# Largest gated value per token: one strided reduction, or absolute values and three unit-step maxima

## The chip, the cores and the metric

The kernel runs on one core of a Trainium2 chip. The metric is the device time of one execution in microseconds (us). Times are compared with the median of the runs shown; the profile is one execution, taken by the hardware profiler.

## The reference, cut to what matters

The network is a patch embedding with text tokens, then two layers of attention and feed-forward on 32 images of 69 tokens with 256 features. The change lies in the feed-forward part of layer 1, which quantizes its activations per token before each product:

```python
def act_quant(x):
    scale = 127.0 / jnp.clip(jnp.max(jnp.abs(x), axis=-1, keepdims=True), 1e-05)
    return jnp.clip(jnp.round(x * scale), -128, 127) / scale
def bit_linear(x, w):
    xq = x + jax.lax.stop_gradient(act_quant(x) - x)
    wq = w + jax.lax.stop_gradient(weight_quant(w) - w)
    return jnp.einsum('bsd,hd->bsh', xq, wq)
h = bit_linear(x, w1)
h = depthwise_conv1d(h.transpose(0, 2, 1), conv_w, conv_b)
h = h.transpose(0, 2, 1)
h = jax.nn.silu(h)
return bit_linear(h, w2)
```

The second `bit_linear` needs, for each token, the largest absolute value among its 1024 gated hidden values (the output of `silu`). That maximum is what the change computes in another way.

## The kernel before, in words

The 32 images are worked on as 16 pairs. Layer 1 is a software pipeline of 22 steps: in step s each engine runs its own list of stages, written out by hand (`body1` of each engine), and every stage works on the pair s minus the stage's lag. So six pairs are in flight, one in each stage. An engine takes its instructions strictly in the order of its list: a stage that waits for a semaphore holds everything behind it on that engine. Engines meet through semaphores and through eight PSUM banks whose readers are counted (`BANKS1` lists who uses a bank, with the lag of each).

The hidden values of a pair lie as 128 partitions x 8 chunks x 2 images x 69 tokens in float32 (1024 features are 8 chunks of 128 partitions; each row of 69 tokens is padded to 70). The tiles `hs`, `yc`, `z` and the two `taps` are cut out of one large SBUF tile named `w1`, which the profile prints as `w`.

What a pair passes through around the change, with the engine and the line:

- PE `spread_scale1` (lag 4, product at L1730) writes the per-token scale to bank d. Bank d also holds the output of two attention heads' sums (`attend0`, lag 2), so this product waits until VectorE's `norm_heads` for image 0 (L1280) has read bank d. ScalarE's `move_spread1` (L841) copies the scale to SBUF as `s1b`.
- PE `hidden_group` (L1764, four groups of two chunks), VectorE `scale_hidden` (L1190, four times), `left_tap` (L1201), `right_tap` (L1207), ScalarE `middle_tap` (L797), VectorE `add_left` (L1213) and `add_right` (L1219): the convolution, into `yc`.
- ScalarE `tanh` (L826), lag 5, then VectorE `gate_hidden` (L1226), lag 5, near the end of VectorE's list: `z` is now the gated value.
- VectorE `hidden_max` (L1232), lag 6, the first stage of VectorE's list: one reduction over the 8 chunks, of absolute values, read with the chunk index innermost (a stride of 140 elements), 1104 elements in and 138 out per partition, into `zmax`.
- PE `turn_max` (L1784), lag 5, transposes `zmax` into bank b; VectorE `z_max` (L1326) reduces over partitions; then `z_step`, `z_inverse`, `z_diagonal` (L1342), PE `spread_scale2`, VectorE `scale_gated` (L1238), ScalarE `round_up` (L803) and `round_down` (L810), PE `ffn_out` (L1794), VectorE `add_ffn` (L1255).

The end of VectorE's list and its start again, one step later, read: ..., `gate_hidden(s-5)`, `stats2(s-3)` (L937), `shift_scores(s-2, 3)` (L923), `row_sums(s-2, 0)`, `variance2`, `norm_heads(s-2, 0)` (L1280), `add_ffn(s-6)` (L1255); then `hidden_max(s-6)` (L1232), `stats1(s-1)` (L1273), `scale_hidden(s-5, 0)` and `(s-5, 1)` (L1190), `z_max(s-6)` (L1326), `variance1`, `z_step`, `scale_hidden(s-5, 2)`, ...

ScalarE's list around the change reads: ..., `move_quantized(s-4)` (L832, waits for a transpose on PE), `move_pt_g(s-2, 2)`, `move_pt_h(s-2, 2)`, `move_spread1(s-4)` (L841), `exp_scores(s-2, 3)` (L624), `norm2(s-3)` (L686), `move_k(s-1)`, `middle_tap`, ...

PE's list from the scale on reads: `spread_scale1(s-4)`, `keys`, `hidden_group` 0, `attend(s-2, 2)`, `hidden_group` 1, `turn_max(s-5)`, `hidden_group` 2, `turn_p(s-2, 3)`, `hidden_group` 3, `values(s-1)` (L1492, which waits until `z_max` has read bank b), `scores(s-1, 0)`, and in the next step `attend(s-3, 3)`, `scores(s-2, 1)` (L1502 and L1504, bank f), whose result VectorE's second `row_max` (L915) needs.

Of the kernel before, what the change touches and what calls it, by code (L numbers as in the profile page):

```python
# [22 lines left out]
ALU = mybir.AluOpType  # L23
ACT = mybir.ActivationFunctionType
X = mybir.AxisListType.X

B, T, D = 32, 69, 256
IMG = 37
PAIRS = B // 2
# [53 lines left out]
def live(s, lag, n):  # L83

    return not isinstance(s, int) or 0 <= s - lag < n
# [61 lines left out]
def program(nc, a, out):  # L147
    ctx = ExitStack()
    with ctx:
        def sb(name, shape, dt=F32):  # L150
            return ctx.enter_context(nc.sbuf_tensor(name, shape, dt))

        def sem(name):
# [32 lines left out]
        o_bias1 = sb("o_bias1", [T, D])  # L186
        wr = sb("wr", [128, KC, E])
        br = sb("br", [T, E])
        w1 = sb("w1", [128, E, KC, HID])
        w2 = sb("w2", [128, E, HC, D])  # L190

        b1 = sb("b1", [128, E, HC])
# [71 lines left out]
        ht = [t[:, 0:HID] for t in pt_t]  # L264
        xgt = [t[:].rearrange("p c b t -> p (c b t)")[:, 0:D] for t in (x2t, ot)]

        ffn = w1[:].rearrange("p e c n -> p (e c n)")
        NW = HFC * 2 * TP
        cut = lambda i: ffn[:, i * NW:(i + 1) * NW].rearrange("p (j b t) -> p j b t", j=HFC, b=2)
        hs, yc, z = cut(0), cut(1), cut(2)  # L270
        taps = [cut(4), cut(5)]
# [69 lines left out]
        v_rows_projected = sem("v_rows_projected")  # L341
        o_bias_made = sem("o_bias_made")
        FN = ("quant_chain quantized scale1_made diag1_made spread1_made hidden_made conv_mid left_made right_made conv_added tanh_made "
              "z_made zmax_made max_turned diag2_chain diag2_made scale2_made spread2_made z_rounded z_int ffn_made out_stored").split()
        F = {n: sem(f"ffn_{n}") for n in FN}

        block = ctx.enter_context(nc.Block())
# [256 lines left out]
        def _(act):  # L604
# [195 lines left out]
            def round_up(p):  # L800
# [2 lines left out]
                act.activation(z[:, :, :, 0:T], z[:, :, :, 0:T], ACT.Identity,  # L803
                               bias=cf[:, CF.at("rounding")][:, 0:1]).then_inc(F["z_rounded"], 1)

            def round_down(p):

                act.wait_ge(F["z_rounded"], p + 1)
                wait(act, F["ffn_made"], p)
                act.activation(zb[:, :, :, 0:T], z[:, :, :, 0:T], ACT.Identity,  # L810
                               bias=cf[:, CF.at("rounding")][:, 1:2]).then_inc(F["z_int"], 1)
# [24 lines left out]
            def move_spread1(p):  # L836

                act.wait_ge(F["spread1_made"], p + 1)
                if p > 0:
                    act.wait_ge(BK["c"], read_after(order, "c", "hidden3", p - 1))  # L840
                act.activation(s1b[:], spread_cols[0].rearrange("p (b t) -> p b t", b=2), ACT.Copy).then_inc(BK["d"], 1)  # L841
# [5 lines left out]
            def body1(s):  # L847
                if live(s, 2, PAIRS):
                    exp_scores(s - 2, 1)
                    move_pt_h(s - 2, 0)  # L850
                    move_pt_g(s - 2, 0)
                    move_v(S, BK, s - 2)
                if live(s, 6, PAIRS):
                    round_up(s - 6)
                if live(s, 3, PAIRS):
                    move_ot(S, BK, s - 3, 1)
                if live(s, 2, PAIRS):
                    move_pt_h(s - 2, 1)
                if live(s, 6, PAIRS):
                    round_down(s - 6)  # L860
                if live(s, 2, PAIRS):
                    move_pt_g(s - 2, 1)
                if live(s, 5, PAIRS):
                    tanh(s - 5)
                if live(s, 2, PAIRS):
                    exp_scores(s - 2, 2)
                if live(s, 1, PAIRS):
                    move_q(S, BK, s - 1, 1)
                if live(s, 0, PAIRS):
                    scale_results(s)  # L870
                if live(s, 4, PAIRS):
                    move_quantized(s - 4)
                if live(s, 2, PAIRS):
                    move_pt_g(s - 2, 2)
                    move_pt_h(s - 2, 2)
                if live(s, 4, PAIRS):
                    move_spread1(s - 4)
                if live(s, 2, PAIRS):
                    exp_scores(s - 2, 3)
                if live(s, 3, PAIRS):  # L880
                    norm2(s - 3)
                if live(s, 1, PAIRS):
                    move_k(S, BK, s - 1, 1)
                if live(s, 4, PAIRS):
                    middle_tap(s - 4, 0)
                    middle_tap(s - 4, 1)
                if live(s, 2, PAIRS):
                    move_pt_g(s - 2, 3)
                    move_pt_h(s - 2, 3)
                if live(s, 4, PAIRS):  # L890
                    middle_tap(s - 4, 2)
                if live(s, 0, PAIRS):
                    norm1(s)
                if live(s, 4, PAIRS):
                    middle_tap(s - 4, 3)
                if live(s, 1, PAIRS):
                    exp_scores(s - 1, 0)
                if live(s, 0, PAIRS):
                    move_xt(s)
# [4 lines left out]
        def _(dve):  # L904
# [317 lines left out]
            def gate_hidden(p):  # L1222
# [2 lines left out]
                rows = lambda v: v[:, :, :, 0:T].rearrange("p j b t -> p (j b) t")  # L1225
                dve.scalar_tensor_tensor(rows(z), rows(z), 1.0, rows(yc), ALU.add, ALU.mult).then_inc(F["z_made"], 1)  # L1226

            def hidden_max(p):

                dve.wait_ge(F["z_made"], p + 1)  # L1230
                wait(dve, F["max_turned"], p)
                dve.tensor_reduce(zmax[:], z[:, :, :, 0:T].rearrange("p j b t -> p b t j"), X, ALU.max,  # L1232
                                  apply_absolute_value=True).then_inc(F["zmax_made"], 1)

            def scale_gated(p):

# [112 lines left out]

            def body1(s):  # L1350
                if live(s, 6, PAIRS):
                    hidden_max(s - 6)
                if live(s, 1, PAIRS):
                    stats1(s - 1)
                if live(s, 5, PAIRS):
                    scale_hidden(s - 5, 0)
                    scale_hidden(s - 5, 1)
                if live(s, 6, PAIRS):
                    z_max(s - 6)
                if live(s, 1, PAIRS):  # L1360
                    variance1(s - 1)
                if live(s, 6, PAIRS):
                    z_step(s - 6)
                if live(s, 5, PAIRS):
                    scale_hidden(s - 5, 2)
                if live(s, 4, PAIRS):
                    x_max(s - 4)
                if live(s, 6, PAIRS):
                    z_inverse(s - 6)
                if live(s, 5, PAIRS):  # L1370
                    scale_hidden(s - 5, 3)
                if live(s, 4, PAIRS):
                    x_step(s - 4)
                if live(s, 6, PAIRS):
                    z_diagonal(s - 6)
                if live(s, 5, PAIRS):
                    left_tap(s - 5)
                    right_tap(s - 5)
                if live(s, 2, PAIRS):
                    row_max(s - 2, 0)  # L1380
                if live(s, 3, PAIRS):
                    row_sums(s - 3, 1)
                if live(s, 2, PAIRS):
                    shift_scores(s - 2, 0)
                    row_max(s - 2, 1)
                if live(s, 3, PAIRS):
                    norm_heads(s - 3, 1)
                if live(s, 2, PAIRS):
                    shift_scores(s - 2, 1)
                if live(s, 6, PAIRS):  # L1390
                    scale_gated(s - 6)
                if live(s, 2, PAIRS):
                    row_max(s - 2, 2)
                if live(s, 4, PAIRS):
                    x_inverse(s - 4)
                if live(s, 2, PAIRS):
                    shift_scores(s - 2, 2)
                    row_max(s - 2, 3)
                if live(s, 5, PAIRS):
                    add_left(s - 5)  # L1400
                if live(s, 4, PAIRS):
                    x_unscale(s - 4)
                if live(s, 5, PAIRS):
                    add_right(s - 5)
                if live(s, 4, PAIRS):
                    x_scale(s - 4)
                    x_diagonal(s - 4)
                    x_round(s - 4)
                if live(s, 6, PAIRS):
                    z_unscale(s - 6)  # L1410
                if live(s, 3, PAIRS):
                    add_projected(s - 3)
                if live(s, 5, PAIRS):
                    gate_hidden(s - 5)
                if live(s, 3, PAIRS):
                    stats2(s - 3)
                if live(s, 2, PAIRS):
                    shift_scores(s - 2, 3)
                    row_sums(s - 2, 0)
                if live(s, 3, PAIRS):  # L1420
                    variance2(s - 3)
                if live(s, 2, PAIRS):
                    norm_heads(s - 2, 0)
                if live(s, 6, PAIRS):
                    add_ffn(s - 6)
# [529 lines left out]
```

## Time and profile before

| what | value |
|---|---|
| runs | 842.84, 844.83, 846.15 us; median 844.83 us |
| profiled execution | span 841.5 us; 3.3 us below the median of the runs, 1.3 us below the fastest |
| PE busy | 775.3 us, 92% of the span |
| VectorE (DVE) busy | 595.4 us, 71% |
| ScalarE (ACT) busy | 439.9 us, 52% |
| GpSimd (POOL) busy | 380.1 us, 45% |

The shares are averages over stages with different limits: embedding with layer 0, the routed experts, and from about 446 us on layer 1. In the page's slices of the span VectorE is busy seven tenths in layer 0, one to four tenths in the experts, and nine tenths or more from about 530 us to the end. The profiler gives the execution's own time as this span; what a run's time holds beyond it is not broken down.

### The profile page before, as it was taken

To read this page: it belongs to the slowest core of one execution; us is meant where nothing else is said; L and a number is where in the kernel's file an instruction comes from. 1 tells how busy PE (TensorE), PEld (TensorE's weight loads), DVE (VectorE), ACT (ScalarE), POOL (GpSimd) and SP (SyncE) were. 2 spreads that over 40 slices of the span, in tenths; PEclk is the share of its full clock that TensorE was granted. 3 is DMA by queue.
4 is the path that set the end of the run, shared out by engine and by line. 5 is a ranking of instruction groups with operands and counts; after the bars stand their busy time and mean duration, and the time that the engine had idled before them with its cause. 6 is when DMAs were issued, how large, how long until landed. Compare 5 with 4: busy or idle time off the path is not lost.

```text
span 841.5 us, 21410 instructions
## 1 busy us (share of the span) xinstructions
PE 775.3 (92%) x7469; PEld 718.8 (85%) x7469; DVE 595.4 (71%) x1446; ACT 439.9 (52%) x1047; POOL 380.1 (45%) x515
## 2 busy tenths in 40 slices
PE   4999999999999977799998998999999999999674
PEld 3999999999999967699998998988888888888463
DVE  0467777677777763144322358999999999999894
ACT  1454444544445532122222467777777777776552
POOL 1434554544555532222215566666666666643100
PEclk8999999999999987899999899999999999999789
DMA  5325321100000211777720000000000000000000
GB/s 175 99 64 200 67 58 14 28 9 9 8 9 12 60 49 16 213 210 207 220 85 14 8 15 9 8 16 15 15 16 16 16 15 16 15 9 7 8 14 15
DMA packets 27443, 43.32 MB, mean 51 GB/s; under 512 B 10549, under 2 KB 21722, under 8 KB 26826
## 3 DMA queue, kind: packets, MB, share of 16 engines
q1 hardware_dynamic: 17930, 33.03, 14.0%
q0 software_dynamic: 5808, 5.63, 3.0%
q10 hardware_dynamic: 3600, 3.28, 1.1%
q8 instruction: 63, 1.03, 0.7%
q14 instruction: 42, 0.34, 0.2%
HBM read 34.04 MB, written 7.88 MB: 50 GB/s over the span
## 4 chain that ended last, share of the span: by engine, by line
PE 55%; DVE 26%; issue 11%; DMA 4%; ACT 1%; POOL 1%; SPq 1%; DVEq 0%; ACTq 0%; POOLq 0%
PE bank_h L1530 5%; PE bank_d L1530 5%; PE bank_f L1504 4%; PE bank_e L1504 4%; PE bank_b L1492 4%; PE bank_g L1515 4%; PE bank_e L1687 3%; PE bank_c L1541 3%; PE bank_c L1699 3%; PE bank_f L1687 3%; DVE diff L923 2%; PE bank_d L1699 2%; PE bank_c L1481 2%; DVE w L1238 2%; PE bank_a L1481 2%
## 5 line engine op out<-in xcount | busy, mean ns | idle before, releaser
L481 POOL TENSOR_TENSOR qbd<-qt,consts_f 128x560 f32<-128x560 f32 x128 | 163.8, 1285 | 186.1 <-PE bank_e L1504 95.5
L630 ACT ACTIVATE pt<-bank_g 69x448 f32<-69x448 f32 x128 | 69.3, 541 | 35.8 <-PE bank_h L1515 34.4
L624 ACT ACTIVATE prob<-diff 112x345 f32<-112x345 f32 x128 | 62.0, 485 | 38.8 <-DVE diff L923 38.8
L1530 PE MATMUL bank_h<-values,pt 69*69 69x68 f32 x1024 | 74.5, 226 | 2.2 <-ACT pt L639 2.2
L1504 PEld LDWEIGHTS bank_e<-kt,qbd 128*112 128x112 f32 x640 | 72.0, 180 | 1.3
L1504 PEld LDWEIGHTS bank_f<-kt,qbd 128*112 128x112 f32 x640 | 72.8, 181 | 0.0
L1504 PE MATMUL bank_f<-kt,qbd 128*112 128x69 f32 x640 | 72.4, 261 | 0.0
L1530 PEld LDWEIGHTS bank_d<-values,pt 69*69 69x69 f32 x1024 | 70.5, 143 | 2.2
L1530 PEld LDWEIGHTS bank_h<-values,pt 69*69 69x69 f32 x1024 | 70.0, 142 | 2.6 <-ACT pt L630 2.5
L1515 PE MATMUL bank_g<-consts_f,prob 112*69 112x112 f32 x512 | 71.9, 263 | 0.0
L1504 PE MATMUL bank_e<-kt,qbd 128*112 128x69 f32 x640 | 71.8, 260 | 0.0
L1530 PE MATMUL bank_d<-values,pt 69*69 69x68 f32 x1024 | 71.8, 226 | 0.0
L1492 PE MATMUL bank_b<-wqkv,xt 128*69 128x256 f32 x256 | 60.8, 380 | 2.7 <-DVE am L1326 2.7
L489 POOL TENSOR_TENSOR veps<-mv,consts_f 69x2 f32<-69x2 f32 x64 | 12.4, 193 | 109.9 <-DVE mv L945 68.3
L797 ACT ACTIVATE w<-w,conv 128x138 f32<-128x138 f32 x128 | 54.7, 492 | 9.6 <-DVE w L1190 9.6
L545 POOL DMA_INDIRECT diff<-expert_rows,tile_tokens x25 | 23.9, 955 | 75.3 <-PE bank_a L1678 61.1
L1515 PEld LDWEIGHTS bank_g<-consts_f,prob 112*69 112x69 f32 x512 | 53.2, 142 | 2.5
L915 DVE TENSOR_REDUCE rowmax<-bank_e 112x5 f32<-112x345 f32 x64 | 32.7, 511 | 28.3 <-PE bank_e L1504 28.1
L1492 PEld LDWEIGHTS bank_b<-wqkv,xt 128*69 128x69 f32 x256 | 34.2, 141 | 18.8 <-issue 4.3
L639 ACT ACTIVATE pt<-bank_h 69x112 f32<-69x112 f32 x128 | 32.3, 252 | 29.0 <-PE bank_h L1515 28.6
L686 ACT ACTIVATE xn<-h,shift,rstd 69x256 f32<-69x256 f32 x64 | 34.7, 591 | 23.4 <-POOL shift L496 23.4
L561 POOL DMA_INDIRECT base<-expert_results,yrow_i x32 | 39.4, 1232 | 13.9 <-issue 7.2
(205 smaller groups left out, 1945.0 us busy)
## 6 DMA issues: line engine op xcount, KB each, us to landing
w<-in_w SPq DMA_DIRECT2D x25, 512.0 KB, 4.1
w<-in_w SPq DMA_DIRECT2D x1, 4096.0 KB, 14.8
patches<-in_patches SPq DMA_DIRECT2D x16, 222.0 KB, 2.6
expert_results<-prob ACTq DMA_DIRECT2D x25, 128.0 KB
expert_rows<-x SPq DMA_DIRECT2D x16, 138.0 KB
out<-h SPq DMA_DIRECT2D x16, 138.0 KB
f_raw<-in_f SPq DMA_DIRECT2D x2, 1024.0 KB, 8.0
wqkv<-in_wqkv SPq DMA_DIRECT2D x2, 768.0 KB
```

The lines of the kernel that those rows point to most:

```text
L481: pool.tensor_tensor(qbd[u % 2][:], q.broadcast_to([128, NG, HPB, QG]), head_mask.unsqueeze(1).unsqueeze(3).broadcast_to([128, NG, HPB, QG ...
L561: pool.indirect_dma_start(yg[:, b, :], None, results, bass.IndirectOffsetOnAxis(yrow_i[:, 2 * p + b:2 * p + b + 1], 0)).then_inc(y_gathere ...
L624: act.activation(prob[u % 2][:], diff[u % 2][:], ACT.Exp, scale=DH ** -0.5).then_inc(S["prob_made"], 1)
L630: act.activation(pt[u % 2][:, :, 0:4, :].rearrange("t h g q -> t g h q"), banks["g"][0:T, 0:4 * SR].rearrange("t (g h q) -> t g h q", g=4, ...
L686: act.activation(dst[:, b, :], row_of(p, b), ACT.Identity, bias=shift[:, which, b:b + 1], scale=rstd[:, which, b:b + 1]).then_inc(S[("x_ma ...
L797: act.activation(yc[:, j, :, 0:T], hs[:, j, :, 0:T], ACT.Identity, bias=conv[:, j, 3:4], scale=conv[:, j, 1:2]).then_inc(F["conv_mid"], 1)
L1492: ins = mm(banks["b"][0:T, b * D:(b + 1) * D], xt[:, c, b, 0:T], wqkv[:, c, 2 * D:3 * D], start=c == 0, stop=c == KC - 1)
L1504: ins = mm(sc[:, g * T:(g + 1) * T], qbd[u % 2][:, g, :, :].rearrange("p h q -> p (h q)"), kt[:, m, b, 0:T], start=False, stop=g == NG - 1)
L1515: ins = nc.tensor.transpose(banks[bank][0:T, at * SR:(at + 1) * SR], prob[u % 2][:, g, :], ident[0:SR, 0:SR])
L1530: ins = mm(heads_out[b][:, hd * (DH + 1):(hd + 1 + AHEAD) * (DH + 1)], pt[u % 2][:, i, :, :].rearrange("k g q -> k (g q)")[:, 0:T], values ...
L1687: ins = mm(banks["ef"[k]][:, j * 128:(j + 1) * 128], w1[:, t % W1_SLOTS, c, j * 128:(j + 1) * 128], xgt[k][:, c * 128:(c + 1) * 128], star ...
L1699: ins = mm(banks["cd"[k]][:, 0:D], ht[k][:, c * 128:(c + 1) * 128], w2[:, bass.ds(e, 1), c, :].rearrange("p e n -> p (e n)"), start=c == 0 ...
```

## The change

The reduction goes. ScalarE gets a new stage `gated_size`: it writes the absolute values of `z` (1104 elements per partition) into `taps[0]`. VectorE takes the maximum of the two halves of the chunks (552 elements), of the quarters (276) and of the eighths (138), each a tensor_tensor whose innermost dimension has unit step, in `taps[1]` and `zmax`. `max_of_halves` stands first in VectorE's list, where the reduction stood; `stats1` and the first `scale_hidden` come between the three. `gated_size` stands in ScalarE's list right behind `move_spread1`, in the step of `gate_hidden`. The SBUF tile `w1` is cut to the size that is used.

```diff
-        w1 = sb("w1", [128, E, KC, HID])
+        NW = HFC * 2 * TP
+        ffn = sb("w1", [128, 6 * NW])
+        w1 = ffn[:, 0:W1_SLOTS * KC * HID].rearrange("p (s c n) -> p s c n", s=W1_SLOTS, c=KC)
...
-        ffn = w1[:].rearrange("p e c n -> p (e c n)")
-        NW = HFC * 2 * TP
...
+            def gated_size(p):
+
+                act.wait_ge(F["z_made"], p + 1)
+                act.activation(taps[0][:, :, :, 0:T], z[:, :, :, 0:T], ACT.Abs).then_inc(F["size_made"], 1)
+
...
                 if live(s, 4, PAIRS):
                     move_spread1(s - 4)
+                if live(s, 5, PAIRS):
+                    gated_size(s - 5)
                 if live(s, 2, PAIRS):
                     exp_scores(s - 2, 3)
...
+            halves, quarters = taps[1][:, 0:4, :, 0:T], taps[1][:, 4:6, :, 0:T]
+
+            def max_of_halves(p):
+
+                dve.wait_ge(F["size_made"], p + 1)
+                dve.tensor_tensor(halves, taps[0][:, 0:4, :, 0:T], taps[0][:, 4:8, :, 0:T], ALU.max).then_inc(F["halves_made"], 1)
+
+            def max_of_quarters(p):
+
+                dve.wait_ge(F["halves_made"], p + 1)
+                dve.tensor_tensor(quarters, halves[:, 0:2], halves[:, 2:4], ALU.max).then_inc(F["quarters_made"], 1)
+
             def hidden_max(p):
 
-                dve.wait_ge(F["z_made"], p + 1)
+                dve.wait_ge(F["quarters_made"], p + 1)
                 wait(dve, F["max_turned"], p)
-                dve.tensor_reduce(zmax[:], z[:, :, :, 0:T].rearrange("p j b t -> p b t j"), X, ALU.max,
-                                  apply_absolute_value=True).then_inc(F["zmax_made"], 1)
+                dve.tensor_tensor(zmax[:], quarters[:, 0], quarters[:, 1], ALU.max).then_inc(F["zmax_made"], 1)
...
             def body1(s):
                 if live(s, 6, PAIRS):
-                    hidden_max(s - 6)
+                    max_of_halves(s - 6)
                 if live(s, 1, PAIRS):
                     stats1(s - 1)
+                if live(s, 6, PAIRS):
+                    max_of_quarters(s - 6)
                 if live(s, 5, PAIRS):
                     scale_hidden(s - 5, 0)
+                if live(s, 6, PAIRS):
+                    hidden_max(s - 6)
+                if live(s, 5, PAIRS):
                     scale_hidden(s - 5, 1)
```

## Rows read from the trace of the kernel before

**Rows 1.** Busy time by stretch: us, PE, PEld, DVE, ACT, POOL, granted clock, DMA, GB/s.

```profile
694.80:715.90 21.10, 20.41 (x213) 18.66 (x212) 21.06 (x49) 16.55 (x39) 13.36 (x18) 1.00 0.06 16
```

**Rows 2.** Timeline of VectorE about the start of a step: start, us, operation.

```profile
712.11 1.29 DVE L1226 SCALAR_TENSOR_TENSOR w<-w 128x1104 f32<-128x1104 f32 x1
...
714.75 0.42 DVE L1280 TENSOR_TENSOR on<-bank_d,rden 69x256 f32<-69x256 f32 x1
715.09 0.86 DVE L1255 SCALAR_TENSOR_TENSOR h<-bank_b,qs,h 69x256 f32<-69x256 f32 x2
715.87 2.07 DVE L1232 TENSOR_REDUCE zmax<-w 128x138 f32<-128x1104 f32 x1
717.87 0.73 DVE L1273 BATCH_NORM_STATS2 stats<-h 69x6 f32<-69x256 f32 x2
718.53 0.42 DVE L1190 TENSOR_TENSOR w<-bank_c,s1b 128x276 f32<-128x276 f32 x1
718.88 0.42 DVE L1190 TENSOR_TENSOR w<-bank_e,s1b 128x276 f32<-128x276 f32 x1
719.23 0.40 DVE L1326 TENSOR_REDUCE am<-bank_b 69x2 f32<-69x256 f32 x1
```

**Rows 3.** Timeline of VectorE, unit-step products of two operands, one after the other.

```profile
700.12 0.29 DVE L1342 TENSOR_TENSOR diag<-consts_f,qs 69x138 f32<-69x138 f32 x1
700.34 1.28 DVE L1201 TENSOR_TENSOR w<-w,conv 128x1088 f32<-128x1088 f32 x1
701.54 1.28 DVE L1207 TENSOR_TENSOR w<-w,conv 128x1088 f32<-128x1088 f32 x1
```

**Rows 4.** Timeline of ScalarE in the same stretch as rows 2.

```profile
714.42 0.40 ACT L832 ACTIVATE x2t<-bank_a 128x276 bf16<-128x276 bf16 x1 [1.18 <-PE bank_a L1754]
...
715.82 0.29 ACT L841 ACTIVATE s1b<-bank_d 128x138 f32<-128x138 f32 x1 [0.20 <-PE bank_d L1730]
716.00 0.48 ACT L624 ACTIVATE prob<-diff 112x345 f32<-112x345 f32 x1
```

**Rows 5.** Timeline of PE in the same stretch.

```profile
715.31 0.47 PE L1730 MATMUL bank_d<-diag,consts_f 69*128 69x138 f32 x2 [0.42 <-DVE on L1280]
...
718.08 0.38 PE L1784 MATMUL bank_b<-consts_f,zmax 128*69 128x128 f32 x2
...
719.10 0.41 PE L1764 MATMUL bank_c<-x2t,w_tok 128*128 128x140 bf16 x4
...
719.78 1.92 PE L1492 MATMUL bank_b<-wqkv,xt 128*69 128x256 f32 x8 [0.28 <-DVE am L1326]
```

**Rows 6.** Groups of ScalarE by line: count, busy us, mean ns, idle before.

```profile
L826 ACT ACTIVATE w<-w 128x1104 f32<-128x1104 f32 x16 | 18.0, 1125 | 4.9 <-DVE w L1219 4.7
L607 ACT ACT_TABLE_LOAD x1 | 1.3, 1283 | 0.7 <-PEq L1947 0.7
```

**Rows 7.** Timeline, one step earlier: the reduction, PE's second scores, VectorE's maximum of them.

```profile
694.79 2.07 DVE L1232 TENSOR_REDUCE zmax<-w 128x138 f32<-128x1104 f32 x1
702.69 1.11 PE L1504 MATMUL bank_f<-kt,qbd 128*112 128x69 f32 x10
703.83 0.52 DVE L915 TENSOR_REDUCE rowmax<-bank_f 112x5 f32<-112x345 f32 x1
```

**Rows 8.** Timeline where the first reduction starts: VectorE and ScalarE.

```profile
525.72 2.03 DVE L1232 TENSOR_REDUCE zmax<-w 128x138 f32<-128x1104 f32 x1
526.63 0.48 ACT L624 ACTIVATE prob<-diff 112x345 f32<-112x345 f32 x1
```

**Rows 9.** Timeline near the end: ScalarE and VectorE where step 19 starts.

```profile
798.39 0.29 ACT L841 ACTIVATE s1b<-bank_d 128x138 f32<-128x138 f32 x1
798.44 2.01 DVE L1232 TENSOR_REDUCE zmax<-w 128x138 f32<-128x1104 f32 x1
```

**Rows 10.** Busy time by stretch near the end, columns as in rows 1.

```profile
767.00:777.00 10.00, 9.16 (x97) 8.23 (x96) 9.97 (x21) 6.33 (x12) 0.81 (x1) 1.00 0.00 0
787.00:792.00 5.00, 2.79 (x10) 1.59 (x9) 4.73 (x10) 3.73 (x4) 0.00 (x0) 0.59 0.00 0
```

More of the change, by code:

```diff
@@ L343, in program @@
         FN = ("quant_chain quantized scale1_made diag1_made spread1_made hidden_made conv_mid left_made right_made conv_added tanh_made "
-              "z_made zmax_made max_turned diag2_chain diag2_made scale2_made spread2_made z_rounded z_int ffn_made out_stored").split()
+              "z_made size_made halves_made quarters_made zmax_made max_turned diag2_chain diag2_made scale2_made spread2_made z_rounded z_int ffn_made out_stored").split()
         F = {n: sem(f"ffn_{n}") for n in FN}
```

## The prediction

> **What bounds the kernel now.** I read the page's slices first: only layer 1 touches the change, and there both PE and VectorE look full. So I cut one whole step of layer 1 out with the busy times by stretch [rows 1]: in 21.10 us VectorE works 21.06 and PE 20.41. VectorE has no gap; PE has two, seen in its timeline: 0.42 us before the product that spreads the first scale, released by VectorE's `norm_heads`, and 0.28 us before the values product, released by `z_max` [rows 5]. VectorE sets the step. The work removed is therefore worth something, and any new wait on VectorE costs its full length.
>
> Then the timelines of VectorE and ScalarE where one step ends and the next begins [rows 2, 4]. The reader is to see an order in time. VectorE finishes the gated value at 712.11 + 1.29 = 713.40, and starts the maximum at 715.87. Between these, ScalarE does not stand free: it waits for PE's transpose until 714.42, then moves tiles, and reaches `move_spread1` at 715.82 and the stage behind it at 716.00. It could not reach `move_spread1` sooner: that copies bank d, which PE writes from 715.31, after VectorE's `norm_heads` of 714.75 to 715.17 [rows 2, 5]. So ScalarE's place behind `move_spread1` is tied to the last 1.1 us of VectorE's own step.
>
> **The change part by part.** *The reduction goes, three maxima come.* From start to start the reduction takes 717.87 - 715.87 = 2.00 us [rows 2]. A tensor_tensor from SBUF takes 0.22 us from start to start with 138 elements and 1.20 with 1088 [rows 3], 1.03 ns per element between. The maxima are not in the trace; by that line 552 elements take 0.65 us, 276 take 0.36 and 138 take 0.22, together 1.23. Bounds: the 1088-element row is the same operation with one operand broadcast, so little can be cheaper than 1.23; at worst they cost what the reduction did, 2.00. I take 1.23, the nearest rows: 0.77 us of VectorE saved per pair.
>
> In rows 3 an operation starts 0.08 us before its predecessor ends (701.54 against 700.34 + 1.28). The Trainium skill, "VectorE: DVE Perf Modes", section "The DRAIN you can't avoid", has it that the next operation waits until the pipe is empty, unless it is not held; with full durations (0.72, 0.43 and 0.29 against 2.07) the saving would be 0.63 us and my sum about 1.8 us higher.
>
> *ScalarE's absolute values.* The nearest row is `tanh`, the same 1104 elements SBUF to SBUF, 1125 ns [rows 6]; I take 1.12. ScalarE has room, 16.55 of 21.10 us busy [rows 1], so its load costs nothing by itself; what stands behind the new stage on its queue is `exp_scores` 3, the norm, keys and the middle taps, which had started at 716.00 and later. No table should be loaded: the trace has one table load in all, though this kernel already runs Exp, Tanh, Abs and Relu [rows 6].
>
> *The new wait.* `max_of_halves` stands first on VectorE and needs `gated_size`; everything of VectorE's step is queued behind it. The dependency on the gated value was met at 713.40, but ScalarE takes the new stage only behind `move_spread1`, at 716.00. It ends at 716.00 + 1.12 = 717.12, and VectorE can start about 0.04 later, at 717.16. VectorE is ready at 715.87. **It stands idle 1.29 us per step.** And this repeats, since the clock of it is VectorE itself: `norm_heads` ends, PE spreads, ScalarE copies, ScalarE takes absolute values, VectorE goes on: 715.17 to 717.16, where before only `add_ffn` (715.09 to 715.87) stood between. PE and ScalarE wait at that point already, so running ahead doesn't help them.
>
> *What is late next.* Count from the start of the first maximum. Halves 0.65, stats1 0.66, quarters 0.36, scale_hidden 0.35: the last maximum starts at 2.02 and lands at 2.31, 0.24 later than the reduction's 2.07. PE, which starts its spread 1.29 us earlier against VectorE than before, stands before `turn_max` from about 0.9 to 2.4 (before, it came there at 718.08 - 715.87 = 2.21 [rows 2, 5]): 1.5 us of idle PE. The transposes take 0.4, so `z_max` starts at 2.85, where VectorE was ready at 2.59: 0.26 lost. Of the 0.77 saved 0.51 is left (before, `z_max` started at 719.23 - 715.87 = 3.36). The values product no longer waits for `z_max`: it runs 1.27 us behind `turn_max` (719.10 - 718.08 + 0.25), at 3.68 and not 3.91. So PE gains only 0.23, and PE's second scores, which ended at 702.69 + 1.11 - 694.79 = 9.01 with VectorE's maximum of them starting at 703.83 - 694.79 = 9.04 [rows 7], end at 8.78: VectorE, ready at 8.53, waits again. **Of 0.77 us saved 0.23 reaches the end of the step.** Then PE has the rest of its step to run, some 16 us unhindered, and reaches the next spread about 0.5 us before `norm_heads` lets it, as now.
>
> *The sum.* Per full step +1.29 - 0.23 = +1.06 us. The first maximum comes in step 6, the last full step is step 16: 11 steps, +11.7. The entry is dearer: the first reduction starts at 525.72 with no `add_ffn` ahead of it, and ScalarE's stage behind `move_spread1` starts at 526.63 [rows 8], so the first maximum starts at 526.63 + 1.12 + 0.04 = 527.79, +2.07; step 6 already held some waiting (-0.3). Steps 17 and 18 lack `stats1` and the scores of a new pair; 1.3 lost and 0.5 saved each, as at step 19's start, where `move_spread1` is at 798.39, so the stage behind it starts near 798.57 and ends near 799.7, against the reduction's 798.44 [rows 9]: +1.6 together. In the last three pairs ScalarE is nearly free, the absolute values are less exposed, and the last maximum has nothing behind it: I take -0.5 for all. Sum: 11.7 + 2.1 - 0.3 + 1.6 - 0.5 = +14.6 us. The profiled execution's span is 841.5 us, 3.3 below the median of 844.83; taking that remainder as unchanged, 844.8 + 14.6 = **859.4 us**.
>
> **The rivals.**
> 1. *The absolute values lie in ScalarE's idle time.* ScalarE is free from 713.24 to 714.42, 1.18 us before the row of 714.42 [rows 4], just when the gated value is ready; taken there, they would end near 714.6, before VectorE's 715.87. Then only the saving is left, 0.23 to 0.77 us over 13 to 16 pairs, about -6.5 us: 838 us. It decides if `gated_size` starts before 714.75, as ScalarE's order would have to allow. Against it: the diff puts it behind `move_spread1`, and queues are in order. Chance 6%.
> 2. *Loss and gain cancel.* If the wait were 0.5 us and not 1.29 (ScalarE's pass far shorter than tanh's, or reached sooner because PE's spread comes sooner) and 0.5 were kept of the saving, the steady steps are even and the entry's 2 us remain: 847 us. Rows 4 and 6 give no reason. Chance 5%.
> 3. *PE's clock falls.* PE gets a wait of 1.5 us per step beside one of 0.5. Where it was idle for nearly half of a stretch, the granted clock was 0.59, that is partly at 1.2 GHz instead of 2.4; at 9.16 of 10 us it was 1.00 [rows 10]. The new step has 20.4 of 22.2 us, 92%, like the latter. If a quarter of each step's PE work ran at half speed, 5 us would be added less 0.5 of slack: 11 x 4.5 = 50 us more, 909 us. Chance 4%.
>
> **How the numbers follow.** Of this kernel a measurement can tell about 0.5% from no change, 4.2 us. The forecast has 85%. Its bounds: the whole 0.77 kept gives +0.52 per full step and about 8 us in all, 853; nothing kept gives +1.29 and about 18 us, 863. With the runs' own spread of some 2 us I give 852 to 865. Rivals 1 and 3 lie outside, 10% together, and the ends of the forecast make up the rest. Slower by over 0.5%: 85 + 4 = 89%; within 0.5%: 5%; faster: 6%.
>
> **What the changed profile would show.** Right: VectorE idle some 1.3 us before the first maximum of each step, released by ScalarE's Abs, about 17 us in all; Abs starting right behind `move_spread1`; maxima near 0.72, 0.43 and 0.29 us long; PE waiting about 1.5 us before `turn_max` for `zmax`, and no more before the values product; a small wait of VectorE before `z_max` and before its second row maximum; steps of 22.2 us instead of 21.1, PE's clock at 1.00 in them. Wrong: Abs starting near 713.4 in a step's terms (rival 1); Abs much under 1.1 us (rival 2); granted clock under 1 in full steps (rival 3); or maxima as long as the reduction, which would leave the wait and take the saving.

## The result, and the profile after

The kernel after takes **883.22 us** (median of 6 runs, 875.24 to 885.26) against 842.68 us before (6 runs, 841.59 to 846.15): ratio 1.0455, interval 1.0433 to 1.0477. (This ratio is not the quotient of the two medians, which is 1.048.) The kernel is slower by more than was predicted: 859.4 us was forecast, with 852 to 865 as the range. The profiled execution took 882.81 us and has a span of 881.0 us.

The page of the kernel after, busy time of each engine:

```profile
PE 792.8 (90%) x7469; PEld 733.0 (83%) x7469; DVE 601.4 (68%) x1478; ACT 457.6 (52%) x1063; POOL 378.5 (43%) x515
```

PE has the same 7469 matmul records as before and is busy 17.5 us longer, and its mean granted clock is 0.946, not 0.964. So more happened than a wait. Below is the timeline of all engines where one full step ends and the next begins, after the change; it answers to [rows 2, 4, 5]. In this kernel L809 is `gated_size`, L1240, L1245 and L1251 the three maxima, L1807 `turn_max`, L1344 `z_max`; L578 is GpSimd's `add_bias` and L481 its `spread_query`.

```profile
720.26 0.29 ACT L846 ACTIVATE s1b<-bank_d 128x138 f32<-128x138 f32 x1 [0.20 <-PE bank_d L1753]
...
720.44 1.12 ACT L809 ACTIVATE w<-w 128x1104 f32<-128x1104 f32 x1
...
721.27 1.27 POOL L578 TENSOR_TENSOR h<-h,o_bias 69x512 f32<-69x512 f32 x1
...
721.59 1.53 DVE L1240 TENSOR_TENSOR w<-w 128x552 f32<-128x552 f32 x1 [1.21 <-ACT w L809]
...
722.50 1.62 POOL L481 TENSOR_TENSOR qbd<-qt,consts_f 128x560 f32<-128x560 f32 x1
...
723.05 0.74 DVE L1291 BATCH_NORM_STATS2 stats<-h 69x6 f32<-69x256 f32 x2
723.71 0.71 DVE L1245 TENSOR_TENSOR w<-w 128x276 f32<-128x276 f32 x1
724.35 0.43 DVE L1197 TENSOR_TENSOR w<-bank_c,s1b 128x276 f32<-128x276 f32 x1
724.70 0.29 DVE L1251 TENSOR_TENSOR zmax<-w 128x138 f32<-128x138 f32 x1
...
725.04 0.44 PE L1807 MATMUL bank_b<-consts_f,zmax 128*69 128x128 f32 x2 [2.37 <-DVE zmax L1251]
...
725.52 0.42 DVE L1344 TENSOR_REDUCE am<-bank_b 69x2 f32<-69x256 f32 x1 [0.17 <-PE bank_b L1807]
```

The wait stands where it was forecast: Abs starts behind `s1b`, takes 1.12 us, and VectorE is idle 1.21 us until it lands. The maxima don't have the forecast length. Halves take 1.53 us instead of 0.72, and quarters 0.71 instead of 0.43; only the eighths take 0.29. Both long ones lie beside a GpSimd operation. Halves ends at 723.12, that is 0.58 us after `add_bias` (721.27 + 1.27 = 722.54); `spread_query`, from 722.50, takes 1.62 us; and quarters ends at 724.42, 0.30 us after that. So PE waits 2.37 us before `turn_max`, not 1.5.

The same operations in the timeline of the kernel after near the end, where GpSimd has no work:

```profile
837.50 0.73 DVE L1240 TENSOR_TENSOR w<-w 128x552 f32<-128x552 f32 x1 [1.30 <-ACT w L809]
838.26 0.45 DVE L1245 TENSOR_TENSOR w<-w 128x276 f32<-128x276 f32 x1
```

Groups of VectorE in the kernel after: count, busy us, mean ns of one, idle before.

```profile
L1240 DVE TENSOR_TENSOR w<-w 128x552 f32<-128x552 f32 x16 | 20.7, 1295 | 18.5 <-ACT w L809 18.5
L1245 DVE TENSOR_TENSOR w<-w 128x276 f32<-128x276 f32 x16 | 10.9, 680 | 0.2
L1344 DVE TENSOR_REDUCE am<-bank_b 69x2 f32<-69x256 f32 x16 | 6.7, 420 | 4.7 <-PE bank_b L1807 4.7
L1251 DVE TENSOR_TENSOR zmax<-w 128x138 f32<-128x138 f32 x16 | 4.6, 290 | 0.0
```

The three maxima together are busy 20.7 + 10.9 + 4.6 = 36.2 us. The 16 reductions they replace took 33.0 us. So the change costs VectorE 3.2 us of busy time instead of saving any, and brings the wait of 18.5 us on top.

PE's timeline one step later:

```profile
748.18 0.70 PE L1807 MATMUL bank_b<-consts_f,zmax 128*69 128x128 f32 x2 [2.37 <-DVE zmax L1251]
748.67 0.67 PE L1787 MATMUL bank_f<-x2t,w_tok 128*128 128x140 bf16 x4
749.14 0.95 PE L1538 MATMUL bank_g<-consts_f,prob 112*69 112x112 f32 x4
```

And these two neighbouring steps by stretch (columns as in [rows 1]):

```profile
721.59:744.72 23.13, 20.35 (x214) 18.66 (x213) 21.57 (x49) 17.45 (x40) 13.63 (x17) 1.00 0.05 14
744.72:769.36 24.64, 21.85 (x214) 19.86 (x213) 21.78 (x49) 17.68 (x40) 13.00 (x17) 0.93 0.05 13
```

The reader sees two costs. The first step lasts 23.13 us at a clock of 1.00, 2.05 more than a step before. The second has the same wait, but behind it the products take 0.67 and 0.95 us, against 0.41 for the first in [rows 5] and 0.55 for the second in the short step: PE came out of its idle time at a lower clock (0.93 as the mean of the step), its busy time is 1.50 us longer for the same 214 records, and the step lasts 1.51 us longer. From 526.02 to 792.49 the 11 full steps take 266.5 us, where before they took 232.3 (525.72 to 758.04). That is 34.2 of the 39.5 us between the two spans. Four of the 11 are of the short kind at a clock of 1.00; the other seven are of the long kind, six at 0.93 and one, of 26.03 us, at 0.87.

### The profile page after: what moved, and what is told of

It reads as the page before. It is cut to its first block, busy times and chain, and to the rows that moved or that the text cites. A ratio compares the mean times of both kernels' runs of the same rounds, so it can differ in the third digit from the quotient of the medians.

```text
span 881.0 us, 21458 instructions
## 1 busy us (share of the span) xinstructions
PE 792.8 (90%) x7469; PEld 733.0 (83%) x7469; DVE 601.4 (68%) x1478; ACT 457.6 (52%) x1063; POOL 378.5 (43%) x515
## 4 chain that ended last, share of the span: by engine, by line
PE 63%; DVE 20%; issue 8%; DMA 4%; ACT 3%; POOL 1%; SPq 1%; DVEq 0%; ACTq 0%; POOLq 0%
PE bank_b L1515 7%; PE bank_h L1553 6%; PE bank_f L1527 5%; PE bank_e L1527 5%; PE bank_g L1538 4%; PE bank_d L1553 4%; PE bank_e L1710 3%; PE bank_c L1564 3%; PE bank_c L1722 3%; PE bank_f L1710 2%; PE bank_d L1722 2%; DVE w L1240 2%; PE bank_c L1504 2%; DVE w L1256 2%; PE bank_a L1504 2%
## 5 line engine op out<-in xcount | busy, mean ns | idle before, releaser
L481 POOL TENSOR_TENSOR qbd<-qt,consts_f 128x560 f32<-128x560 f32 x128 | 162.3, 1274 | 207.9 <-PE bank_e L1527 110.5
L1538 PE MATMUL bank_g<-consts_f,prob 112*69 112x112 f32 x512 | 75.2, 271 | 0.0
L1515 PE MATMUL bank_b<-wqkv,xt 128*69 128x256 f32 x256 | 66.0, 404 | 0.0
L1538 PEld LDWEIGHTS bank_g<-consts_f,prob 112*69 112x69 f32 x512 | 55.8, 148 | 2.5
L1515 PEld LDWEIGHTS bank_b<-wqkv,xt 128*69 128x69 f32 x256 | 37.3, 154 | 17.0 <-issue 3.9
L686 ACT ACTIVATE xn<-h,shift,rstd 69x256 f32<-69x256 f32 x64 | 34.7, 592 | 23.6 <-POOL shift L496 23.6
```

The source lines that it names most:

```text
L481: pool.tensor_tensor(qbd[u % 2][:], q.broadcast_to([128, NG, HPB, QG]), head_mask.unsqueeze(1).unsqueeze(3).broadcast_to([128, NG, HPB, QG ...
L1515: ins = mm(banks["b"][0:T, b * D:(b + 1) * D], xt[:, c, b, 0:T], wqkv[:, c, 2 * D:3 * D], start=c == 0, stop=c == KC - 1)
L1538: ins = nc.tensor.transpose(banks[bank][0:T, at * SR:(at + 1) * SR], prob[u % 2][:, g, :], ident[0:SR, 0:SR])
```

## The experiments

The theory from these rows: (a) the wait costs what was forecast; (b) VectorE's two-operand maxima and GpSimd's operations hold each other up; (c) through (b) PE's wait passes into a fall of its clock. The rivals: the pass itself slows something on ScalarE; the maxima are slow whatever stands beside them; the long steps come from the collision itself, not from the clock. All results:

| kernel | median us | ratio to before, interval | full step after the first, us |
|---|---|---|---|
| after | 883.22 | 1.0455 (1.0433 to 1.0477) | 23.1 and 24.6 |
| 1 pass only | 843.77 | 1.0014 (0.9991 to 1.0038) | 21.1 |
| 2 wait only | 862.61 | 1.0223 (1.0198 to 1.0248) | 22.36 |
| 3 maxima only | 863.7 | 1.0234 (1.0171 to 1.0296) | 21.2 to 21.9, two of 26.3 |
| 4 absolute values early | 863.34 | 1.0256 (1.0212 to 1.0299) | 21.2 to 21.9, two of 26.2 |
| 5 GpSimd held | 860.18 | 1.0191 (1.0163 to 1.0219) | 22.04 |
| 6 PE kept busy, 18 products | 895.47 | 1.0599 (1.0568 to 1.063) | 24.62 |
| 7 early, GpSimd's order changed | 846.93 | 1.0036 (1.0004 to 1.0068) | 20.94 |
| 8 before, GpSimd's order changed | 844.58 | 1.0004 (0.9986 to 1.0023) | 21.1 |
| 9 PE kept busy, 9 products | 868.82 | 1.0319 (1.0278 to 1.0359) | 23.14 |
| 10 as 7, pass later in the first and last pairs | 845.74 | 1.0010 (0.9987 to 1.0034) | 20.94 |

The first full step is left out of the last column. In the profiled executions of runs 2, 6, 7, 8 and 10 it is 2.4 to 3.7 us longer than the steps behind it, at a granted clock of 0.85 to 0.89; in the kernel before it takes 21.33 us at 1.00. Run 8 has it too, 24.59 us at 0.86, and nothing of the change is in that kernel. So this length is not put down to the change.

**1. The pass alone.** The kernel before, with the new stage written where the change has it, and nothing reading its result; only the operations that overwrite its result or its input wait for it (the first of the two is shown).

```diff
+                if live(s, 5, PAIRS):
+                    gated_size(s - 5)
...
+                wait(dve, F["size_made"], p)
                 dve.tensor_tensor(taps[0][:, :, :, 1:T], hs[:, :, :, 0:T - 1], tap_weight(0), ALU.mult).then_inc(F["left_made"], 1)
```

> The kernel before with ScalarE's pass of absolute values added behind move_spread1, its result read by nobody; the reduction still takes z. Theory (the change costs through VectorE's wait for the pass, through maxima that wait for GpSimd, and through PE's clock): ScalarE has 4.5 us free in a step and nobody waits for the pass, so 842 to 846 us, within 0.5% of before, the reductions at 2.07 us. Rival (the pass itself, 1.12 us of ScalarE in front of the fourth exponential, the norm and the taps, delays the step): at least 0.5 us per full step, 850 us or more.

Measured 843.77 us, no difference that can be told. The pass costs nothing by itself; that rival falls.

**2. The wait alone.** The stage on ScalarE is added as in run 1. The reduction stays, but reads the absolute values from `taps[0]` and so waits for ScalarE.

```diff
-                dve.wait_ge(F["z_made"], p + 1)
+                dve.wait_ge(F["size_made"], p + 1)
...
-                dve.tensor_reduce(zmax[:], z[:, :, :, 0:T].rearrange("p j b t -> p b t j"), X, ALU.max,
+                dve.tensor_reduce(zmax[:], taps[0][:, :, :, 0:T].rearrange("p j b t -> p b t j"), X, ALU.max,
```

> The kernel before with the pass, and the old reduction reading the pass's result: the wait alone, no tensor_tensor maxima. Theory: VectorE idle 1.2 us before each reduction, reductions unchanged at 2.07 us since they read one operand; 13 steps of 1.2 and an entry of 2 give about 860 us; if PE's clock falls already with a wait of some 1.3 us before the transposes, up to 870. Rival (maxima beside GpSimd are the whole loss): 842 to 848 us. Rival (the wait is the whole loss): 875 to 885 us.

Measured 862.61 us. One step in this kernel, by stretch:

```profile
663.76:686.12 22.36, 20.63 (x214) 18.67 (x213) 21.12 (x47) 17.45 (x40) 13.35 (x17) 1.00 0.06 15
```

The step grows by 22.36 - 21.08 = 1.28 us, against 1.29 forecast for the stall. The run also holds the control for (b). Its timeline of all engines at the start of that step:

```profile
663.43 1.27 POOL L578 TENSOR_TENSOR h<-h,o_bias 69x512 f32<-69x512 f32 x1
...
663.76 2.07 DVE L1239 TENSOR_REDUCE zmax<-w 128x138 f32<-128x1104 f32 x1 [1.20 <-ACT w L809]
...
664.67 1.14 POOL L481 TENSOR_TENSOR qbd<-qt,consts_f 128x560 f32<-128x560 f32 x1
```

The same two GpSimd operations lie over VectorE's first operation as in the kernel after, but a reduction has one tensor operand: it takes 2.07 us as ever, and `spread_query` 1.14, not 1.62.

**3. The maxima alone.** Maxima of `z` itself, with no pass and no wait; the absolute values are left out of the computation.

```diff
-                if live(s, 5, PAIRS):
-                    gated_size(s - 5)
...
-                dve.wait_ge(F["size_made"], p + 1)
+                dve.wait_ge(F["z_made"], p + 1)
-                dve.tensor_tensor(halves, taps[0][:, 0:4, :, 0:T], taps[0][:, 4:8, :, 0:T], ALU.max).then_inc(F["halves_made"], 1)
+                dve.tensor_tensor(halves, z[:, 0:4, :, 0:T], z[:, 4:8, :, 0:T], ALU.max).then_inc(F["halves_made"], 1)
```

> The changed kernel without the pass: the three maxima are taken of z itself, so the absolute values are left out of the computation. Theory: no idle time before the first maximum; the maxima still meet GpSimd's bias addition and query spread, so the first two take between 0.75 and 1.5 us where they meet and the saving of 0.77 us per step is mostly eaten: 836 to 850 us. Rival (no collision with GpSimd, maxima at 0.72, 0.43, 0.29 us): 0.2 to 0.5 us saved per step, 834 to 839 us.

Measured 863.7 us: this missed. The maxima take 0.72, 0.43 and 0.29 us, as the prediction had them, since VectorE now starts them before `add_bias` and `spread_query`. Then GpSimd is the one held up. From the timeline of all engines in this kernel (L493 is the power that gives `rstd`, one over the deviation, for the norm, L1358 is VectorE's `z_diagonal`, L1206 and L1212 are VectorE's two taps, L686 is ScalarE's norm, L1467 PE's transposes of it):

```profile
736.70 3.26 POOL L493 TENSOR_TENSOR rstd<-veps,consts_f 69x2 f32<-69x2 f32 x1
736.71 0.29 DVE L1358 TENSOR_TENSOR diag<-consts_f,qs 69x138 f32<-69x138 f32 x1
...
736.92 1.28 DVE L1206 TENSOR_TENSOR w<-w,conv 128x1088 f32<-128x1088 f32 x1
...
738.12 1.28 DVE L1212 TENSOR_TENSOR w<-w,conv 128x1088 f32<-128x1088 f32 x1
...
740.04 0.19 POOL L496 TENSOR_TENSOR shift<-shift,rstd 69x2 f32<-69x2 f32 x1
...
740.26 1.09 ACT L686 ACTIVATE xn<-h,shift,rstd 69x256 f32<-69x256 f32 x2 [1.50 <-POOL shift L496]
...
741.41 0.47 PE L1467 MATMUL bank_a<-consts_f,xn 69*128 69x69 f32 x4 [1.01 <-ACT xn L686]
```

An operation of 2 elements per partition, 0.70 us elsewhere, takes 3.26: it ends 0.56 us after the second tap. The norm comes late by that, ScalarE waits 1.50 and PE 1.01 us, and twice (570.32 to 596.56, 618.48 to 644.83) the clock falls behind this wait and a step takes 26.24 and 26.35 us. So the collision has a price on either engine. Who began first does not tell here who is held up: by the profile `rstd` began 0.22 us before the first tap.

**4. The absolute values early.** The kernel after, with `gated_size` ahead of `move_quantized`, where ScalarE is idle: rival 1 of the prediction, made to happen.

```diff
+                if live(s, 5, PAIRS):
+                    gated_size(s - 5)
                 if live(s, 4, PAIRS):
                     move_quantized(s - 4)
...
-                if live(s, 5, PAIRS):
-                    gated_size(s - 5)
```

> The changed kernel with the pass moved up ScalarE's list, ahead of move_quantized, where ScalarE was idle 1.17 us. Theory: the wait before the first maximum goes (under 0.1 us), PE's wait before the transposes falls under 1 us, its clock stays at 1.00 in full steps, and what is left is the maxima's meeting with GpSimd: 836 to 850 us. Rival (the wait is not what costs; the maxima are): 865 us or more.

Measured 863.34 us: this missed too, in the same way as 3. The wait is gone in all full steps, and the time is no better than with the wait alone (862.61). Two steps by stretch, an ordinary and a long one:

```profile
658.98:680.92 21.94, 20.73 (x213) 18.81 (x212) 20.98 (x51) 17.41 (x40) 16.55 (x17) 1.00 0.06 15
724.80:751.04 26.24, 25.22 (x211) 23.20 (x210) 21.30 (x51) 17.03 (x38) 17.67 (x20) 0.80 0.05 12
```

In the ordinary step GpSimd is busy 16.55 us, against 13.36 before [rows 1]; the operations on its list are the same.

**5. GpSimd held back.** The kernel after, but GpSimd starts its second query spread, and what stands behind it, only when the maxima are done, and the bias addition goes to the end of its list. VectorE's and ScalarE's lists are untouched.

```diff
                     deviation2(s - 3)
-                if live(s, 2, PAIRS):
-                    add_bias(s - 2)
+                if live(s, 5, PAIRS):
+                    pool.wait_ge(F["zmax_made"], s - 4)
...
                     spread_query(s - 1, 3)
+                if live(s, 2, PAIRS):
+                    add_bias(s - 2)
```

> The changed kernel, with GpSimd kept away from the maxima: from the second query spread on it waits until the pair's maximum is made, and the bias addition goes to the end of its step; ScalarE's pass stays where the change put it. Theory (the maxima are long because they wait for GpSimd): halves 0.72, quarters 0.43 us; the wait for the pass stays at 1.2 us; the step falls from 23.1 to about 22.2 us, what the prediction worked out, with PE's wait before the transposes near 1.5 us and its clock at 1.00: 856 to 863 us. Rival (the maxima are long by themselves, two operands of one tile): halves stay at 1.5 us, 875 us or more.

Measured 860.18 us. The timeline of all engines in this kernel (L1242, L1247, L1253 are the maxima here) at the start of a step:

```profile
704.89 0.73 DVE L1242 TENSOR_TENSOR w<-w 128x552 f32<-128x552 f32 x1 [1.20 <-ACT w L811]
...
706.21 0.42 DVE L1247 TENSOR_TENSOR w<-w 128x276 f32<-128x276 f32 x1
...
706.91 0.29 DVE L1253 TENSOR_TENSOR zmax<-w 128x138 f32<-128x138 f32 x1
...
707.25 0.44 PE L1809 MATMUL bank_b<-consts_f,zmax 128*69 128x128 f32 x2 [1.27 <-DVE zmax L1253]
707.28 1.14 POOL L481 TENSOR_TENSOR qbd<-qt,consts_f 128x560 f32<-128x560 f32 x1 [2.66 <-DVE zmax L1253]
```

The same VectorE instructions on the same data, with nothing of GpSimd's beside them, take what the prediction had given them. All full steps take 22.04 or 22.05 us at a clock of 1.00 (22.2 and 1.00 forecast), and the run takes 860.18 us (859.4 forecast). That the two times lie so close is in part luck: between the profiled executions of before and of run 5 the 11 full steps grow by 242.5 - 232.3 = 10.2 us (11.7 forecast), and all the rest of the 16.4 us between the spans, 6.2, lies outside them (2.9 forecast). What the prediction lacked is (b) and what follows from it.

**6 and 9. PE kept busy through its wait.** The kernel after, with products of the identity matrix into bank b before PE waits for the last maximum, for all pairs but the last two; nobody reads them. Only n differs, 18 in the first of the two runs and 9 in the second.

```diff
+                bank_is_free("b", "turn_max", p)
+                if p < PAIRS - 2:
+                    for _ in range(n):
+                        mm(banks["b"][:, 0:128], ident, ident, start=True, stop=True)
                 pe.wait_ge(F["zmax_made"], p + 1)
-                bank_is_free("b", "turn_max", p)
```

> The changed kernel, with 18 products of the identity ahead of the transposes, where PE waited 2.4 us idle (their result is overwritten). Waits and maxima stay. Theory (where PE idled so long its clock fell in most steps, for some 1.5 us a step): granted clock 1.00 in all full steps, every one of them 23.1 us like the clean ones, 8 x 1.5 + 2.9 us less: 866 to 871 us. Rival (the longer steps have another cause): still steps of 24.6 us, 878 us or more.

With 18 products: 895.47 us, mis-sized. PE's timeline in that run has them as 36 records:

```profile
706.48 4.23 PE L1807 MATMUL bank_b<-consts_f 128*128 128x128 f32 x36
```

They take 4.23 us where 2.4 were to be filled, and the transposes come late. From the second full step on the steps are uniform and the clock is 1.00, but they are as long as the long ones, 24.62 us, and so the time decides nothing. Hence the second size:

> The kernel after, with 9 identity products on PE into bank b ahead of its wait for the last maximum (all pairs but the last two; the output is unchanged). In the run with 18 such products they took 4.07 us, 0.226 each, so 9 take 2.03 us and fit into the 2.4 us that PE waits there. The collision of the maxima with GpSimd and the wait for the absolute values stay as they are. Theory (the alternation of 23.1-us and 24.6-us steps is PE's clock, which falls in the step after the 2.4 us of idle): granted clock 1.00 in the full steps from step 7 on, steps uniform at 23.1 us, so eight of the steps lose about 1.5 us and the first more: 868 us, 864 to 873. Rival (the long steps come from the collision itself, with another alignment of GpSimd every second step): steps still alternate between 23.1 and 24.6 at a clock of 1.00, and the time stays at 881 to 885.

With 9 products: 868.82 us, as the theory had it. The timeline and, below it, the step by stretch:

```profile
688.38 1.54 DVE L1240 TENSOR_TENSOR w<-w 128x552 f32<-128x552 f32 x1 [1.20 <-ACT w L809]
...
689.30 2.22 PE L1807 MATMUL bank_b<-consts_f 128*128 128x128 f32 x18
...
691.84 0.44 PE L1810 MATMUL bank_b<-consts_f,zmax 128*69 128x128 f32 x2 [0.31 <-DVE zmax L1251]
```

```profile
688.38:711.52 23.14, 22.41 (x232) 20.71 (x231) 21.58 (x50) 17.45 (x40) 13.65 (x17) 1.00 0.05 13
```

VectorE's wait and the collision are as in the kernel after, PE does more work, and the run is 14 us faster by the medians: every full step takes 23.1 or 23.2 us and none 24.6. That shows (c).

**7, 8 and 10. Without the wait, and with the collision off the path.** Runs 7 and 8 move `add_bias` to the end of GpSimd's list without holding it back. Run 7 has the absolute values early as well, run 8 is the kernel before.

```diff
                     deviation2(s - 3)
-                if live(s, 2, PAIRS):
-                    add_bias(s - 2)
...
                     spread_query(s - 1, 3)
+                if live(s, 2, PAIRS):
+                    add_bias(s - 2)
```

> The changed kernel with the pass moved up ScalarE's list as in the fourth run, and GpSimd's second query spread and first deviation ahead of its bias addition. Theory (with the pass early, what was left of the loss is GpSimd's norm waiting behind the two taps, 3.3 us instead of 0.7, which makes the next pair's norm and PE late): the power of the deviation takes under 1.5 us, PE no longer waits for the normalized rows, the clock stays at 1.00, steps 20.6 to 21.1 us: 834 to 843 us. Rival (the maxima save nothing and cost a further collision elsewhere): 850 us or more.

> The kernel before with GpSimd's order of the seventh run, without the change. Theory: VectorE's 21.1 us bound the step and nobody waits for GpSimd, so 840 to 846 us, the same as before. Rival (GpSimd's order alone gives the gain of the seventh run, if there is one): 838 us or less.

Run 8: 844.58 us, so the order by itself is worth nothing. Run 7: 846.93 us, which misses its 834 to 843. Its full steps behind the first take 20.94 us against 21.08, as the theory had it, but the first takes 24.60, and in the drain (the last steps, which have no new pairs) the early stage waits up to 3.00 us for the gated value. Run 10 tests whether the early stage is the cause of both losses; for those pairs it stands behind `move_quantized`:

```diff
+                if live(s, 5, PAIRS) and 1 <= s - 5 < 14:
+                    gated_size(s - 5)
                 if live(s, 4, PAIRS):
                     move_quantized(s - 4)
+                if live(s, 5, PAIRS) and not 1 <= s - 5 < 14:
+                    gated_size(s - 5)
```

> The run with the absolute values ahead of the transpose's move and GpSimd's order changed, but for the pairs 0 and 14 on, where ScalarE takes the absolute values right behind move_quantized, since there the gated value comes later than the transpose that move_quantized waits for. Theory (without collision and without the wait, the maxima are worth what the prediction's rival 1 said, 0.1 to 0.2 us per step, and the earlier run lost it again at the entry, 2.9 us, and in the drain, 2.9 us): full steps of 20.9 to 21.0 us, first step about 21.5 to 22, the drain's step 13.7 us, together 839 to 843 us against 844 before. Rival (the entry's long step is the clock that falls whatever ScalarE's order): first step again 24.6 us, total 843 to 845, no difference from before.

845.74 us, no difference from before: the rival had it right, with the time 0.74 above its range. The first two full steps of run 10 by stretch:

```profile
527.66:552.24 24.58, 23.93 (x215) 22.06 (x216) 21.16 (x50) 18.04 (x42) 15.33 (x18) 0.86 0.03 7
552.24:573.18 20.94, 20.52 (x213) 18.74 (x212) 20.67 (x51) 17.30 (x40) 15.68 (x17) 1.00 0.06 16
```

The first step runs partly at the lower clock and lasts 3.2 us longer than before (525.72 to 547.05, 21.33). Run 8, the kernel before but for GpSimd's order, takes 24.59 us at 0.86 there, so neither the maxima nor the early stage is needed for it. Nor is the drain shorter: from the end of the full steps to the last maximum it takes 69.8 us (761.60 to 831.40), against 69.4 in run 7 (760.53 to 829.92) and 68.0 in run 8 (762.33 to 830.35). The eleven steps behind the first give back 1.6 us in all (229.9 against 231.6). With VectorE's wait gone and the collision moved off the path, the cheaper maximum is worth 0.14 us per step. The collision itself is not gone: GpSimd is busy 15.68 us per step, against 14.10 in run 8 with the same order. No version here beats the kernel before.

## Why the prediction was wrong

**The wait** was right: place, release and size. 1.20 us idle where 1.29 was forecast, Abs at 1.12, and the wait alone lengthens the step by 1.28.

**The step that failed** is the cost of the three maxima: "together 1.23. Bounds: the 1088-element row is the same operation with one operand broadcast [...] at worst they cost what the reduction did, 2.00". The row was right for the operation by itself: run 5 has 0.73, 0.42 and 0.29, which is 0.66, 0.34 and 0.21 from start to start, 1.21 together. The upper bound was not one. Beside GpSimd's two operations the halves take 1.53 and the quarters 0.71, so the three take 1.53 + 0.71 + 0.29 = 2.53 us against 1.44 in run 5. The 1.09 us between the two is the whole difference of the steps, 23.14 (run 9) less 22.04 (run 5) = 1.10.

The trace of before could have told it. Its timeline of GpSimd, at the gated value, at the reduction and right behind it [rows 2]:

```profile
712.53 1.86 POOL L481 TENSOR_TENSOR qbd<-qt,consts_f 128x560 f32<-128x560 f32 x1 [4.49 <-ACT qt L660]
...
716.83 1.27 POOL L578 TENSOR_TENSOR h<-h,o_bias 69x512 f32<-69x512 f32 x1
718.06 1.14 POOL L481 TENSOR_TENSOR qbd<-qt,consts_f 128x560 f32<-128x560 f32 x1
```

One and the same operation takes 1.86 us beside the gated value, which has two tensor operands from SBUF (712.11 to 713.40), and 1.14 beside `stats1` and the first `scale_hidden`, which have one from SBUF. `add_bias` lies over the end of the reduction and takes its 1.27 us. The prediction counted only waits on semaphores and never asked what GpSimd, which no such wait ties to the maxima, does in the same microseconds.

The Trainium skill, "SBUF — State Buffer", section "Who interferes with whom", says that a VectorE instruction with two SBUF inputs contends with a GpSimd instruction that reads SBUF, that the port pair they share is an exclusive lock, that issue order decides who blocks, and that `tensor_reduce` never contends on trn2. The runs agree on which operations meet: the reduction stays at 2.07 us over both GpSimd operations (run 2), halves go to 1.53 beside them. On the order they agree in part. Halves and `spread_query` begin second and are the ones held up, but in run 3 the record of `rstd` begins 0.01 us before `z_diagonal` and 0.22 us before the first tap, and it still takes 3.26. Whether a record begins when the operation asks for its operands, no run here shows.

**The saving.** 0.23 of 0.77 us was said to reach the end of the step. With the collision away (runs 5 and 2) 22.36 - 22.04 = 0.32 is kept. The terms that led there also hold in run 5: PE waits 1.27 us before the transposes (1.5 forecast) and `z_max` 0.17 (0.26 forecast).

**The clock** was rival 3, given 4%, with the argument that a step of 92% busy PE would keep it. In run 5, with the wait forecast, that is so: 1.00. In the kernel after PE waits 2.4 us, and the clock falls in seven of the 11 full steps. The rival's size, 4.5 us in every step, was too large: a long step lasts about 1.5 us more than a short one, and one of them 2.9 more. And it came on top of the forecast, as a consequence of the missed term, not in its place.

**The sum.** From the ratios, on 842.7 us: wait and saving +16.1 us (run 5; +14.6 forecast), the collision +10.8 more (run 9 less run 5), the clock +11.5 more (after less run 9), together +38.3 (the medians differ by 40.5); the interval of each ratio reaches 0.2 to 0.4%, or 2 to 3.5 us, to either side. The steps of the profiled executions say much the same of the last two terms: 11 of them take 242.5 us in run 5, 254.6 in run 9 and 266.5 after, 12.1 and 11.9 more.

**Open.** Why the clock fell behind some waits of 2.37 us and not behind others (748.18 against 725.04), why in run 3 it fell behind two waits of 1.01 us and not behind others of the same length, while it stood at 1.00 behind all the waits of 1.27 us in the full steps of run 5, and why at the entry it fell behind 1.88 or 1.89 us of idle time in runs 8 and 10 and not in the kernel before, which has the same 1.89 there, was not settled. So the length of a single wait does not tell here whether the clock falls.

## What to carry to other kernels

When an operation with one tensor operand is replaced by one with two on VectorE, read GpSimd's timeline over the same microseconds before pricing it: an isolated row gives the price only where GpSimd is idle, and a small GpSimd operation can pay for the whole of the VectorE operations that it meets (3.26 us instead of 0.70 in run 3). When a change adds idle time to PE on its critical path, price the idle time and, as a case of its own, the products behind it at the lower clock. An experiment that only fills that idle time, or only moves the other engine's work, tells the two apart at little cost.

## What was not expected of the hardware

The power operation of 2 elements per partition took 3.26 us instead of 0.70 beside two VectorE operations of 1.28 us that follow each other: it ended only 0.56 us after the second, so GpSimd did not get in between them. And PE with 18 more matmul records per step finished the kernel 14 us sooner than PE left idle for the same time (868.82 against 883.22).
